# The row of reciprocal norms: by DMA through device memory instead of a spread and transposes

### What does this kernel compute?

```python
z_l = einsum('bnd,ed->bne', h, W_lang)
z_g = einsum('bnd,ed->bne', h, W_grav)
v   = einsum('bnd,ed->bne', h, W_V)
zn  = z_l / maximum(norm(z_l, axis=-1), EPS)            # reciprocal norms, one per node
A_l = maximum(einsum('bnd,bmd->bnm', zn, zn), 0) * not_eye
A_g = exp(-d2(z_g) / (2 sigma^2)) * not_eye
K   = w_l * row_stochastic(A_l * adj) + (1 - w_l) * row_stochastic(A_g * adj)
out = einsum('bnm,bmd->bnd', K, v) @ W_O.T
```

### Which lines change?

The row is written as 256 values to an internal DRAM tensor and read back broadcast to 128 partitions, into `M[s][:, 2, 0:256]`. SP's stores, loads and these transfers are put in the order of the slots. The last row (batch set 1, last turn, second kernel layer) keeps the spread and the transposes. The semaphores count 16 a row.

```diff
+        norm_row = [nc.dram_tensor(f"norm_row{s}", [nodes], F32, kind="Internal").ap() for s in range(2)]
 @block.sync
+            def norm_rows(s, j, l):
+                row = norm_row[s].rearrange("(t p) -> p t", p=P)
+                sp.wait_ge(rn_ready[s], j * 2 + (l + 1))
+                sp.dma_start(row, rnq[s][:, 0, :]).then_inc(mat_ready[s], 16)
+                sp.wait_ge(mat_ready[s], 16 * (j * 2 + (l + 1)))
+                sp.dma_start(M[s][:, 2, 0:nodes],
+                             norm_row[s].unsqueeze(0).to_broadcast([P, nodes])).then_inc(bc_done[s], 16)
+            def middle_slot(s, js, l, r, jr):
+                if jr:
+                    store(r, jr - 1)
+                if jr + 1 < TURNS:
+                    sp.wait_ge(x2l_ready[r], jr * 2 + 2)
+                    load(r, jr + 1)
+                norm_rows(s, js, l)
             load(1, 0)
+            norm_rows(0, 0, 0)
             for i in range(TURNS - 1):
-                for s in range(2):
-                    sp.wait_ge(x2l_ready[s], i * 2 + 2)
-                    load(s, i + 1)
-                store(0, i)
-                store(1, i)
+                middle_slot(1, i, 0, 0, i)
+                middle_slot(0, i, 1, 1, i)
+                norm_rows(1, i, 1)
+                norm_rows(0, i + 1, 0)
+            e = TURNS - 1
+            middle_slot(1, e, 0, 0, e)
+            middle_slot(0, e, 1, 1, e)
 @block.tensor, middle_slot / seam_slot / last_slot
-                norm_rows(r, jr, 0)     # and the like: two transposes at the head of each slot
                 project_hi(s, js, l, 0, (0, 1, 2, 3))
 @block.vector
-                spread_l(s, js, l)      # in middle and seam slots
-            def kernel_rows(s, j, l):
+            def kernel_rows(s, j, l, rows=None):
-                dve.wait_ge(bc_done[s], j * 2 + (l + 1))
+                dve.wait_ge(bc_done[s], 16 * (j * 2 + (l + 1)))
+                norms = M[s][:, 2, 0:nodes] if rows is None else rows
                 for n in range(NT):
-                    ins = stt(m[:, n, :], psum[s][:, 0, 0:nodes], rnq[s][:, 0, n:n + 1], m[:, n, :],
+                    ins = stt(m[:, n, :], norms, rnq[s][:, 0, n:n + 1], m[:, n, :],
                               ALU.mult, ALU.mult, accum_out=deg[s][:, 0, n:n + 1])
```

More of the change, by code:

```diff
@@ L310, in store @@
                 sp.dma_start(out_tiles[:, bass.ds((j * 2 + s) * NT, NT), :], CUR[s]).then_inc(stored[s], 16)
+            def norm_rows(s, j, l):
+                row = norm_row[s].rearrange("(t p) -> p t", p=P)
+                sp.wait_ge(rn_ready[s], j * 2 + (l + 1))
+                with nc.allow_non_contiguous_dma("a column of norms"):
+                    sp.dma_start(row, rnq[s][:, 0, :]).then_inc(mat_ready[s], 16)
[9 more added lines that the diff above has]
+                norm_rows(s, js, l)
             sp.wait_ge(prep_pe, 24)
             load(1, 0)
+            norm_rows(0, 0, 0)
             for i in range(TURNS - 1):
-                for s in range(2):
-                    sp.wait_ge(x2l_ready[s], i * 2 + 2)
-                    load(s, i + 1)
-                store(0, i)
-                store(1, i)
+                middle_slot(1, i, 0, 0, i)
[5 more added lines that the diff above has]
+            middle_slot(0, e, 1, 1, e)
             store(0, TURNS - 1)
@@ L539, in values_tail, with last_norm_rows @@
                 last.then_inc(v_done[s], 1)
[L541 to L545, removed]
+            def last_norm_rows(s, j, l):
+                pe.wait_ge(mat_ready[s], 16 * (j * 2 + (l + 1)))
                 for t in range(NT):
                     last = flip(psum[s][:, 0, t * P:(t + 1) * P], squares(M[s][:, 2, :])[:, t, :])
-                last.then_inc(bc_done[s], 1)
+                last.then_inc(bc_done[s], 16)
             def transpose_k(s, j, l, lo_next=None):
@@ L636, in seam_slot @@
             def seam_slot(s, js, l, r, jr, jn):
-                if jr is not None:
-                    norm_rows(r, jr, 1)
                 project_hi(s, js, l, 0, (0, 1, 2, 3))
@@ L676, in last_slot @@
             def last_slot(s, j, r):
-                norm_rows(r, j, 1)
                 project_hi(s, j, 1, 0, (0, 1, 2, 3))
@@ L692, in last_slot @@
                 symmetrise(s, j, 1, 1)
-                norm_rows(s, j, 1, values_in_bank=False)
+                last_norm_rows(s, j, 1)
                 values_tail(s, 1, 1)
@@ L1256, in squares_l, with last_spread_l @@
                 ts(sq_l[s][:], diag[s][:, 0, :], EPS_KERNEL ** 2, None, ALU.max).then_inc(sq_ready[s], 1)
-            def spread_l(s, j, l):
+            def last_spread_l(s, j, l):
                 dve.wait_ge(rn_ready[s], j * 2 + (l + 1))
@@ L1261, in spread_l @@
                     squares(M[s][:, 2, :])[:, 0:NT, :],
-                    rnq[s][:, 0, :].unsqueeze(2).to_broadcast([P, NT, P])).then_inc(mat_ready[s], 1)
+                    rnq[s][:, 0, :].unsqueeze(2).to_broadcast([P, NT, P])).then_inc(mat_ready[s], 16)
             def cosine_start(s, j, l):
@@ L1439, in seam_slot @@
                     norm_var(r, jn, 0)
-                spread_l(s, js, l)
                 gauss_start(s, js, l)
@@ L1464, in last_slot @@
                 gauss_start(s, j, 1)
-                spread_l(s, j, 1)
+                last_spread_l(s, j, 1)
                 cosine_start(s, j, 1)
-                kernel_rows(s, j, 1)
+                kernel_rows(s, j, 1, rows=psum[s][:, 0, 0:nodes])
                 kernel_mix(s, j, 1)
```

### What does the profiler show before the change?

How to read it: one execution, slowest core, us unless ns; L and a number is a source line. 1 busy time by engine, 2 the same in 40 slices (tenths; PEclk the granted TensorE clock), 3 DMA queues, 4 the chain that set the end, 5 groups by cost and what they waited for, 6 DMA issues and landing times.

```text
span 2000.7 us, 33983 instructions
## 1 busy us (share of the span) xinstructions
PE 1970.4 (98%) x13052; PEld 1784.7 (89%) x13052; DVE 1646.4 (82%) x4367; ACT 1083.4 (54%) x2060; POOL 149.6 (7%) x199
## 2 busy tenths in 40 slices
PE   7999999999999999999999999999999999999998
PEld 6889899989989999898989989999998988989997
DVE  5678878888888888888888888888878888887886
ACT  5555546455554655546455554655546455554643
POOL 0000010100001000010100001000010100001001
PEclk9999999999999999999999999999999999999999
DMA  4100010010101000010000001001010000001000
GB/s 148 53 11 12 1 43 1 12 32 12 32 1 43 1 12 33 1 43 1 29 16 11 33 1 43 1 11 33 7 37 1 33 11 12 32 1 43 1 11 32
DMA packets 23666, 44.65 MB, mean 22 GB/s; under 512 B 2640, under 2 KB 2896, under 8 KB 23504
## 3 DMA queue, kind: packets, MB, share of 16 engines
q1 hardware_dynamic: 23504, 42.48, 6.3%
HBM read 25.70 MB, written 16.78 MB: 21 GB/s over the span
## 4 chain that ended last, share of the span: by engine, by line
PE 89%; DVE 4%; ACT 4%; issue 2%; DMA 0%; SPq 0%; POOLq 0%; POOL 0%; DVEq 0%; ACTq 0%
PE psum L505 12%; PE psum L490 12%; PE psum L341 11%; PE psum L480 7%; PE psum L479 7%; PE psum L349 7%; PE psum L431 6%; PE psum L345 5%; PE psum L538 5%; PE psum L532 4%; PE psum L531 4%; PE psum L435 3%; PE psum L517 2%; ACT full L717 2%; PE psum L581 1%
## 5 line engine op out<-in xcount | busy, mean ns | idle before, releaser
L1028 DVE TENSOR_TENSOR zs<-psum,zs 128x512 fp32r<-128x512 f32 (+1 forms) x456 | 265.5, 610 | 82.2 <-ACT zs L717 82.2
L717 ACT ACTIVATE zs<-psum 128x512 fp32r<-128x512 f32 (+1 forms) x456 | 233.7, 535 | 158.3 <-PE psum L490 102.0
L505 PE MATMUL psum<-xs,zs 128*128 128x256 f32 x2048 | 268.2, 284 | 0.0
L505 PEld LDWEIGHTS psum<-xs,zs 128*128 128x128 f32 x2048 | 256.1, 191 | 2.4
L717 ACT ACTIVATE vs<-psum 128x512 fp32r<-128x512 f32 x128 | 77.1, 602 | 282.0 <-PE psum L538 279.5
L349 PE MATMUL psum<-ident,full 128*128 128x128 f32 x1348 | 191.8, 274 | 5.1 <-DMA full<-in_L_gnn_wk_dram 5.0
L349 PEld LDWEIGHTS psum<-ident,full 128*128 128x128 f32 x1348 | 154.2, 141 | 31.4 <-DVE full L1122 11.1
L431 PE MATMUL psum<-vs,zs 128*128 128x512 f32 x512 | 141.9, 399 | 1.6 <-ACT vs L717 1.6
L341 PE MATMUL psum<-vs,zs 128*128 128x512 f32 x512 | 138.0, 391 | 1.1 <-DVE vs L1028 1.1
L1104 DVE BATCH_NORM_STATS2 stats<-full 128x6 f32<-128x512 f32 x192 | 129.9, 691 | 4.4
L1516 POOL TENSOR_TENSOR rnq<-sq_l,minus_half 128x2 f32<-128x2 f32 x64 | 60.1, 938 | 891.3 <-DVE sq_l L1256 891.3
(11 more groups left out here) (209 smaller groups left out, 5062.6 us busy)
## 6 DMA issues: line engine op xcount, KB each, us to landing
full<-in_x_dram SPq DMA_DIRECT2D x32, 512.0 KB, 3.6
out_dram<-full SPq DMA_DIRECT2D x31, 512.0 KB, 2.9
full<-in_L_gnn_W_lang_dram SPq DMA_DIRECT2D x2, 1024.0 KB, 5.3
full<-in_L_gnn_W_grav_dram SPq DMA_DIRECT2D x2, 1024.0 KB, 6.9
full<-in_L_gnn_W_O_dram SPq DMA_DIRECT2D x2, 1024.0 KB, 5.5
full<-in_L_gnn_W_V_dram SPq DMA_DIRECT2D x2, 1024.0 KB, 5.1
out_dram<-full SPq DMA_DIRECT2D x2, 256.0 KB, 2.0
full<-in_adj_dram SPq DMA_DIRECT2D x1, 256.0 KB, 2.6
```

The lines of the kernel that those rows point to most:

```text
L505: last = mm(halves(bank)[:, n, :], y[:, e, n * P:(n + 1) * P], HTH[s][:, e, :], start=(y is ZH[s][kind] and e == 0 and n == 0), stop=(y is ...
L717: return nc.scalar.activation(dst, src, func, **kw)
L1028: return tt(dst, src, plain(hi), ALU.subtract)
```

### What were the times without the change?

| | |
|---|---|
| time, median of 3 runs | 2003.62 us |
| profiled execution, span | 2000.7 us |
| TensorE matmul busy | 1970.4 us (98%) |
| VectorE busy | 1646.4 us (82%) |
| ScalarE busy | 1083.4 us (54%) |
| GpSimd busy | 149.6 us (7%) |
| DMA queue, share of 16 engines | 6.3% |

### What was predicted before the run?

TensorE was taken to bound the kernel (89% of the chain of waits): 2003.6 us less 13.9 for the transposes gives 1989.7, plus about 1.5 given back gives 1991 us, range 1985 to 2008.

### Faster or slower?

The kernel now needs 7.0% more time.

The changed kernel takes 2141.6 us, median of 4 runs (2138.82 to 2152.24), against 2003.42 us before. The ratio is 1.070, 95% interval 1.0686 to 1.0714: 138 us slower, where 1991 us was forecast.

A forecast was written before the change was run, and what follows sets the result against it.

The forecast's parts named there:

- 63 pairs are worth 13.9 us: Transposes of norm_rows directly ahead of the next projection: removing 63 pairs at 0.22 us saves 13.9 us of TensorE.
- The 1.5 us given back in the forecast: TensorE arrives 0.22 us earlier at operands from ScalarE, so about 1.5 us of the saving is lost.
- The write lands after 2.2 us: Column write between the norms and kernel_rows: 2.2 us, the time a 0.5 KB column took.
- The read lands after 2.2 us: Reading the row back ahead of kernel_rows: another 2.2 us after the write.
- Behind the load of x the row fits with half a microsecond to spare: Middle slot: transfers queued behind the 512 KB load deliver the row at about 985.5, before kernel_rows at 986.21.
- seam slots have 4 us more: Seam slots issue no load of x, so the row's transfers have 4 us more there.
- A little lateness is hidden ahead of the transposes of K: K is finished before TensorE has done the projections ahead of its transposes, so a slightly late row costs nothing.
- the strongest way to the other side: Transfers take 2 to 3 us longer; kernel_rows stalls VectorE about 1 us in 32 middle slots: 2021 us; slower, chance 0.20.

### Why was the prediction wrong?

The main cause: the write of the column, 256 elements of 4 bytes each into one 1 KB of device memory, takes 8.3 us from issue to completion, and the read waits for it. With this write sent as 128 runs of 8 bytes into the same 1 KB and no other line altered (the row then comes back in another order), the kernel takes 1996.4 us and not 2141.6. With the write left out altogether it takes 1996.2, and with the same 256 elements written to SBUF, or to device memory 512 bytes apart (both with the row read from elsewhere), 1996.4 and 1996.3.

A turn has four slots: two middle slots, in which a load of x is issued, and two seam slots, which issue none. `kernel_rows` is VectorE's first use of the row, and K, which TensorE transposes afterwards, follows from it.

Step by step:

1. TensorE bounds the kernel here, a pair of transposes with 0.22 us stands in the path in each slot, and 63 pairs are worth 13.9 us. The mechanism was right, the size was not. With both transfers left out the kernel is 6.5 us faster (1996.37 against 2002.85). The row of the chain that carried the 0.22 us was multiplied by all 63 slots. TensorE's busy time fell by 11.3 us, 0.18 us a pair. In the seam slots TensorE meets ScalarE's Gaussian soon after, in the product of x with the adjacency matrix, and that wait grew from 5.5 to 10.4 us in all, by 4.9 us, so these slots gave back most of what they had saved. The 1.5 us given back in the forecast was named for the right reason and was a third of those 4.9.

2. The write lands after 2.2 us. This is the step that failed. The figure was taken from a transfer of 128 elements of 4 bytes, but from device memory into SBUF, the other direction, and used for a write of 256 into device memory. Measured: 8.3 us as the median, 7.6 at least. The DMA engines had moved the data 1.2 us after the issue; the rest was waiting for the completion.

3. The read lands after 2.2 us. Also too small: the same 2.2 us was used for a read that fills 128 KB, and it took 4.8 us. By itself it does no harm: read alone, the row lands after 3.4 us and the kernel takes 1996.2 us; behind the faster write of 8-byte runs it takes 4.0 us and fits too. Write and read together took about 13.1 us (8.3 + 4.8) against the 10.1 us that a middle slot of the kernel before had between the norms and `kernel_rows`.

4. Behind the load of x the row fits with half a microsecond to spare, and seam slots have 4 us more. The load does cost something: with the row put ahead of it the kernel took 2120.1 us, 21.5 less than 2141.6. But 7.9 us for the write and 5.0 for the read do not fit without a load either, since the two seam slots of a turn had 10.3 and 12.4 us in the kernel before. So the seams wait too: VectorE waited for 62 of the 63 rows in the changed kernel, 140.9 us in all.

5. A little lateness is hidden ahead of the transposes of K, and the strongest way to the other side ends at 2021 us. That way was named with its mechanism, but with a weight of 2 to 3 us in the middle slots alone; the write was 6 us above its figure in the median, and 5.4 at least (7.6 against 2.2), in every slot. Lateness was hidden indeed: VectorE waited 140.9 us, while between the kernel without the transfers and the changed one TensorE's idle time rises by 105.7 us (35.1 to 140.8, span less busy time). But its busy time rises by 37.1 us (1959.1 to 1996.2) for the same instructions; together that is the whole difference of the spans, 142.8 us. The prediction had no term for this. A part of it is TensorE's clock: after 3.37 us of idling it ran at a granted clock of 0.53 for the next 3.6 us. By the mean granted clocks, 0.989 over 2137.0 us against 0.999 over 1994.2 us, the clock makes about 21 us of the 37 (an estimate: 0.011 x 2137.0 - 0.001 x 1994.2 = 21.5); what the other 16 us are stays open.

How the pages bear on it. The Trainium skill, "DMA: Bandwidth & Descriptors", section "Anatomy of one DMA — SWDGE (gpsimd) path", describes a transfer that GpSimd issues; it puts most of the fixed cost on the receipt from the target memory, heaviest for device memory. The transfers here are issued by SP, and for the slow write the trace agrees that the time is behind the data (the packets were done 1.2 us after the issue, the completion came 7.6 us after it). Device memory alone was not slower than SBUF, though: 256 elements took 2.0 us there at 512 bytes from each other and 2.2 us in SBUF. The Trainium skill, "DMA: Bandwidth & Descriptors", section "Specifications", says that below 512 B the DMA engines do a read-modify-write. That by itself does not make them slow here: 256 writes of 4 bytes, 512 bytes apart, land after 2.0 us; those in one 1 KB take 8.3.

What stays open: what exactly the small writes into one 1 KB share. That the read of a row slows the next write into it is ruled out, as the first write, ahead of any read, took 7.9 us. Runs of 8 bytes are half as many, each twice as wide, and put both norms of a partition side by side, and the three were not taken apart. They cut the excess over the 2.0 us of the scattered write from 6.3 us to 1.9, more than by half, so that a fixed cost for each write does not explain it. That such writes are taken one after another was argued, not shown.

### What carries over to other kernels?

A DMA time may be borrowed only from a transfer with the same direction, piece size and spacing; a small scatter into device memory that something waits for must be measured first, and sent as wider runs, or spread apart, where it can be (wider runs change the order of the values, which the reader of the row must then expect). A hop through memory costs two completions in a row, so compare their sum with the time from producer to first reader, in each kind of slot. And where work leaves the bounding engine, ask in each slot whether that engine soon meets a wait for another whose chain did not get shorter: those slots return little.

### What did the runs show of the hardware?

- 256 writes of 4 bytes from SBUF: 8.3 us to completion into one 1 KB of device memory (median; 7.6 and 7.9 in two slots without a load ahead of it), 2.0 us into device memory at a distance of 512 bytes, 2.2 us into SBUF. 128 writes of 8 bytes into one 1 KB: 3.9 us, and 3.0 in a slot without a load ahead.
- A 1 KB row broadcast to 128 partitions landed after 3.0 to 3.4 us from the adjacency matrix, and after 4.0 to 5.0 us from a row written just before; what makes that difference was not tried.
- A wait of 3.37 us on TensorE was followed by 3.6 us at a granted clock of 0.53, one of 2.33 us a slot earlier by 3.6 us at 1.00. So a short wait can cost more than its own length, and not each one does.
